# A graph layer on one core: 16 instead of 8 rows per partition, and fewer, larger transfers

## What was changed

R goes from 8 to 16, so there are 4 blocks instead of 8 and neighbouring partitions read adj 512 KB apart instead of 256 KB. x comes in two transfers (a quarter and the rest) instead of four. Only row tile 4 is loaded in halves early; row tiles 5 to 7 come as whole loads. Of the last eight row tiles, the last but one is loaded in thirds instead of halves. The stores on the sync queue become two (three blocks; 14 of the last block's 16 rows per partition) instead of nine. The loops of TensorE and VectorE are shorter or cover more, and GpSimd instead of ScalarE waits for the stores.

```diff
-    R = 8
+    R = 16
...
-    TAIL = [HALVES] * (2 * SLOTS - 1) + [[sum(PIECES[:2]), sum(PIECES[2:4]), PIECES[4], PIECES[5]]]
+    THIRDS = [sum(PIECES[:2]), sum(PIECES[2:4]), sum(PIECES[4:])]
+    TAIL = [HALVES] * (2 * SLOTS - 2) + [THIRDS, THIRDS[:2] + PIECES[4:]]
...
-            for q in range(NQ):
-                sp.dma_start(base[:, q * QB:(q + 1) * QB, :], x_v[:, q * QB:(q + 1) * QB, :]).then_inc(x_loaded[q], 16)
+            sp.dma_start(base[:, 0:QB, :], x_v[:, 0:QB, :]).then_inc(x_loaded[0], 16)
+            sp.dma_start(base[:, QB:NB, :], x_v[:, QB:NB, :]).then_inc(x_loaded[1], 16)
             for r in range(SLOTS):
                 load(0, r)
-            for r in range(SLOTS, 2 * SLOTS):
-
-                slot_used(0, r, NP // 2)
-                load(0, r, 0, HC)
-                slot_used(0, r, NP)
-                load(0, r, HC, N)
-            for r in range(2 * SLOTS, R):
+
+            slot_used(0, SLOTS, NP // 2)
+            sp.dma_start(adj_rows[:, 0, 0:HC], adj_v[0, SLOTS, :, 0:HC]).then_inc(early_loaded, 16)
+            slot_used(0, SLOTS, NP)
+            sp.dma_start(adj_rows[:, 0, HC:N], adj_v[0, SLOTS, :, HC:N]).then_inc(adj_loaded[0], 16)
+            for r in range(SLOTS + 1, R):
                 slot_used(0, r, NP)
                 load(0, r)
...
-            for b in range(NB - 1):
-                sp.wait_ge(out_ready, (b + 1) * R)
-                sp.dma_start(out_v[:, b, :], base[:, b, :]).then_inc(stored, 16)
-            for first, end in ((0, R - 4), (R - 4, R - 2)):
-                sp.wait_ge(out_ready, NT - R + end)
-                sp.dma_start(out_v[:, NB - 1, first * D:end * D],
-                             base[:, NB - 1, first * D:end * D]).then_inc(stored, 16)
+            sp.wait_ge(out_ready, NT - R)
+            sp.dma_start(out_v[:, 0:NB - 1, :], base[:, 0:NB - 1, :]).then_inc(stored, 16)
+            sp.wait_ge(out_ready, NT - 2)
+            sp.dma_start(out_v[:, NB - 1, 0:(R - 2) * D], base[:, NB - 1, 0:(R - 2) * D]).then_inc(stored, 16)
...
-                dve.wait_ge(x_loaded[q], 16)
+                if q < len(x_loaded):
+                    dve.wait_ge(x_loaded[q], 16)
...
-            for k in range(SLOTS):
-                dve.wait_ge(adj_loaded[k], 16)
-                sum_row_tile(0, k)
-            with dve.Fori(1, NI - 2) as i:
+
+            with dve.Fori(0, NI - 2) as i:
                 for k in range(SLOTS):
-
-                    dve.wait_ge(adj_loaded[k], i * 16 + 32)
+                    dve.wait_ge(adj_loaded[k], i * 16 + 16)
                     sum_row_tile(i, k)
...
-            with pe.Fori(0, NI - 1) as i:
-                for k in range(SLOTS):
-                    second_half(i, k)
-                    first_half(i, k + 1)
-            for k in range(SLOTS):
-                second_half(NI - 1, k)
-                if k + 1 < SLOTS:
-                    first_half(NI - 1, k + 1)
+
+            with pe.Fori(0, NT // 2 - 1) as i:
+                second_half(i, 0)
+                first_half(i, 1)
+                second_half(i, 1)
+                first_half(i, 2)
+            second_half(NT // 2 - 1, 0)
+            first_half(NT // 2 - 1, 1)
+            second_half(NT // 2 - 1, 1)
...
+                    if r == SLOTS:
+
+                        act.wait_ge(early_loaded, 16)
                     next_weights(0, r)
...
-            act.wait_ge(stored, 16 * (NB + 3))
```

More of the change, by code:

```diff
@@ L95, in bank @@
             return gram[:, b * BANK:(b + 1) * BANK]
-        x_loaded = [sem(f"x_loaded{q}") for q in range(NQ)]
+        x_loaded = [sem("x_loaded_first"), sem("x_loaded_rest")]
+        early_loaded = sem("early_loaded")
         adj_loaded = [sem(f"adj_loaded{s}") for s in range(SLOTS)]
@@ L127, in _, with load @@
         def _(sp):
-            def load(b, r, first=0, end=N):
-                sp.dma_start(adj_rows[:, r % SLOTS, first:end],
-                             adj_v[b, r, :, first:end]).then_inc(adj_loaded[r % SLOTS], 16)
+            def load(b, r):
+                sp.dma_start(adj_rows[:, r % SLOTS, :], adj_v[b, r, :, :]).then_inc(adj_loaded[r % SLOTS], 16)
             def slot_used(b, r, pieces):
                 sp.wait_ge(gram_used, (b * RB + (r // SLOTS - 1)) * RP + (r % SLOTS * NP + pieces))
-            for q in range(NQ):
-                sp.dma_start(base[:, q * QB:(q + 1) * QB, :], x_v[:, q * QB:(q + 1) * QB, :]).then_inc(x_loaded[q], 16)
+            sp.dma_start(base[:, 0:QB, :], x_v[:, 0:QB, :]).then_inc(x_loaded[0], 16)
+            sp.dma_start(base[:, QB:NB, :], x_v[:, QB:NB, :]).then_inc(x_loaded[1], 16)
             for r in range(SLOTS):
                 load(0, r)
-            for r in range(SLOTS, 2 * SLOTS):
-                slot_used(0, r, NP // 2)
-                load(0, r, 0, HC)
-                slot_used(0, r, NP)
-                load(0, r, HC, N)
-            for r in range(2 * SLOTS, R):
+            slot_used(0, SLOTS, NP // 2)
[3 more added lines that the diff above has]
+            for r in range(SLOTS + 1, R):
                 slot_used(0, r, NP)
@@ L186, in _ @@
                 nc.gpsimd.tensor_tensor(b_q, b_q, h[:, q, :, :], ALU.add).then_inc(base_ready, 1)
+            pool.wait_ge(stored, 16 * 4)
         @block.vector
@@ L327, in buffer_free @@
             def buffer_free(i, m):
-                pe.wait_ge(gram_used, i * RP + (m - 2))
+                pe.wait_ge(gram_used, i * (2 * NP) + (m - 2))
             def second_half(i, k):
@@ L336, in first_half @@
             def first_half(i, k):
-                pe.wait_ge(weights_ready, i * SLOTS + (k + 1))
+                pe.wait_ge(weights_ready, i * 2 + (k + 1))
                 for u in range(NP // 2):
```

## The program it belongs to

```python
h = relu(layernorm(x))                        # over the 64 features
Ax = adj @ h
outer = 0.01 * sum(h * Ax, axis=1, keepdims=True)
out = x + (1.0 - 0.1 * h - outer)
```

## Baseline

| what | value |
|---|---|
| median of 3 runs | 641.41 us (641.26 to 642.32) |
| the profiled execution's own time | 641.59 us |
| its span | 639.7 us |
| VectorE busy | 609.0 us (95%) |
| TensorE matmul busy | 552.2 us (86%) |
| ScalarE busy | 141.8 us (22%) |
| moved by DMA | 272.71 MB, mean 426 GB/s |
| loads of adj of 4096 KB | 52, median 29.4 us from issue to landing |
| loads of adj of 2048 KB | 22, median 24.9 us |

### One profiled run, no edit

One profiled execution on the slowest core, in us unless ns is written; L12 is line 12 of the kernel. 1 busy time (PEld: TensorE's weight loads), 2 busy tenths in 40 slices (PEclk: granted clock), 3 DMA queues, 4 the chain that ended last, 5 costly groups with the idle time before them and its releaser, 6 DMA issues.

```text
span 639.7 us, 7265 instructions
## 1 busy us (share of the span) xinstructions
PE 552.2 (86%) x2112; PEld 374.8 (59%) x2112; DVE 609.0 (95%) x818; ACT 141.8 (22%) x411; POOL 14.5 (2%) x14
## 2 busy tenths in 40 slices
PE   0699999999999988888889889889889888899995
PEld 0566666666666655555556556556556555566663
DVE  7999999999999999999999999999999999999998
ACT  3442212222122212212112122122122122122211
POOL 0071000000000000000000000000000000000000
PEclk9999999999999999999999999999999999999999
DMA  8999999999999999999999999999999999999998
GB/s 350 428 430 431 426 441 428 426 434 432 441 428 428 428 432 434 438 428 428 428 432 438 434 430 426 428 436 434 434 430 426 428 438 432 421 428 430 428 424 328
DMA packets 13911, 272.71 MB, mean 426 GB/s; under 512 B 1744, under 2 KB 2000, under 8 KB 4176
## 3 DMA queue, kind: packets, MB, share of 16 engines
q1 hardware_dynamic: 13616, 272.57, 99.5%
q10 hardware_dynamic: 288, 0.07, 0.0%
HBM read 270.53 MB, written 2.10 MB: 426 GB/s over the span
## 4 chain that ended last, share of the span: by engine, by line
PE 70%; DVE 14%; issue 8%; DMA 6%; DVEq 1%; ACT 0%; SPq 0%
PE gram L295 70%; DVE adj_rows L249 10%; DMA adj_rows<-adj 5%; DVEq L249 1%; DVE h L223 1%; DVE squares L210 1%; DVE total L204 1%; DVE hilo L233 1%; DMA base<-x 1%; DVE hilo L232 0%; DVE h L205 0%; ACT hT L369 0%; DVEq L254 0%; PE gram L307 0%; DVE rstd L218 0%
## 5 line engine op out<-in xcount | busy, mean ns | idle before, releaser
L249 DVE SCALAR_TENSOR_TENSOR adj_rows<-adj_rows,gram 128x1536 f32<-128x1536 f32 (+1 forms) x384 | 578.2, 1572 | 23.3 <-PE gram L295 21.9
L295 PE MATMUL gram<-hT,weights 128*128 128x512 f32 x2048 | 541.1, 406 | 60.2 <-DVE adj_rows L249 57.3
L295 PEld LDWEIGHTS gram<-hT,weights 128*128 128x128 f32 x2048 | 365.3, 188 | 235.0 <-DVE adj_rows L249 164.1
L373 ACT CAST weights<-hT 128x128 fp32r (+1 forms) x64 | 27.4, 428 | 346.5 <-PE gram L295 346.5
L403 ACT ACTIVATE unread<-partial 128x6 f32 (+1 forms) x63 | 13.1, 209 | 111.9 <-DVE adj_rows L249 111.9
L249 DVE DVE_READ_ACCUMULATOR adj_rows<-adj_rows,gram (+1 forms) x384 | 31.8, 83 | 0.0
L307 PE MATMUL gram<-ident,hilo 128*128 128x128 f32 x64 | 11.9, 351 | 22.0 <-DVE hilo L233 21.3
L374 ACT CAST weights<-hT 64x128 fp32r (+1 forms) x64 | 28.6, 447 | 0.7
L375 ACT CAST weights<-hT 64x128 fp32r (+1 forms) x64 | 28.5, 446 | 0.7
L307 PEld LDWEIGHTS gram<-ident,hilo 128*128 128x128 f32 x64 | 9.6, 181 | 24.1 <-issue 17.7
L407 ACT ACTIVATE base<-base,outer (+1 forms) x63 | 22.0, 349 | 7.2
(11 more groups left out here) (19 smaller groups left out, 8.1 us busy)
## 6 DMA issues: line engine op xcount, KB each, us to landing
adj_rows<-adj SPq DMA_DIRECT2D x52, 4096.0 KB, 29.4
adj_rows<-adj SPq DMA_DIRECT2D x22, 2048.0 KB, 24.9
base<-x SPq DMA_DIRECT2D x4, 512.0 KB, 5.9
out<-base SPq DMA_DIRECT2D x7, 256.0 KB, 21.7
adj_rows<-adj SPq DMA_DIRECT2D x1, 1536.0 KB, 26.9
adj_rows<-adj SPq DMA_DIRECT2D x1, 1280.0 KB, 29.7
adj_rows<-adj SPq DMA_DIRECT2D x1, 768.0 KB, 31.0
adj_rows<-adj SPq DMA_DIRECT2D x1, 512.0 KB, 31.9
```

The costliest lines, as they stand in the source:

```text
L249: return nc.vector.scalar_tensor_tensor(out=a, in0=a, scalar=-R_CONST, in1=products, op0=ALU.mult, op1=ALU.mult, accum_out=accum)
L295: ins = nc.tensor.matmul(out_j, weights[:, k % 2, s, :], hT[:, c + j:c + j + BANK], start=(s == 0), stop=(s == 1))
L373: nc.scalar.copy(weights[:, r % 2, 0, :], rows[:, b, r, :])
```

## Timing with the edit

New time over old: 1.0019, so close to no change.

The kernel after took 642.88 us (median of 11 runs, 641.58 to 644.01) against 641.28 us for the kernel before on the same chip (640.93 to 642.32): a ratio of 1.0019, interval 1.0012 to 1.0027. It is slower, by 1.6 us, and the time lies above the forecast range. The traced execution of it, at 641.96 us, is one of its shorter ones.

What follows compares the result with a forecast made beforehand. The prediction took the DMA transfers, about 430 GB/s from 44 to 620 us, as the bound. Sum: 641.4 + 1.0 (gap) - 0.4 (larger packets of x) - 1.7 (tail) = 640.3 us, range 638.4 to 642.4.

Steps and rivals of the forecast that it cites:

- What bounds the kernel: From 44 to 620 us transfers bound at about 430 GB/s: 9.7 us per row tile, against 8.98 us on VectorE.
- The place and the mechanism of the gap: Row tile 5's single load waits for row tile 1, about 55.2 us; earlier transfers last to about 56 us; gap about 1 us.
- The size of the start: At the start, row tiles begin about 1.2 us later; a 1.0 us transfer gap, less 0.4 us for larger packets.
- larger packets of x: At the start, loading x in larger packets should return about 0.4 us.
- The tail: At the end, piece 3 of row tile 62 runs before its last transfer lands, taking 1.7 us off.
- The stride: Adj reads 512 KB apart: taken as neutral; rival: half a per cent slower, adding 3 us, 643.5 us; chance of slower 0.19.

Runs made afterwards that it cites:

- second trace of the kernel after: Trace from running the kernel after again with no edit; traced execution 641.71 us, median 641.71 us against 641.40 us for before, ratio 1.0008.

## Afterwards

### Why the prediction was wrong

**The main cause.** The new start makes the transfers run dry once. x's second part lands later, so VectorE begins the row tiles later (37.40 instead of 35.53 us), and row tile 5, now one whole load, may be issued only when all of row tile 1 is used up, at 55.97 us; by then the earlier loads are nearly through, and DMA falls to 299 GB/s from 56 to 60 us (412 before). The two loads of row tiles 5 and 6 then take 20.7 to 21.1 us together where 19.4 to 19.6 us is usual: a loss of 1.1 to 1.7 us in a kernel whose transfers otherwise run on. Four measurements show that it is these two parts together that cost the time. The new start put alone into the kernel before: 643.07 against 641.40 us, +1.7. x in two transfers alone: 641.64 against 641.43. Whole loads of row tiles 5 to 7 alone: 641.50 against 641.43. And in the kernel after, on one chip: unchanged 643.41 us, with the halves back 641.36, with x in four transfers back 641.69, with before at 641.38. Neither part has a visible cost without the other; only together do they cost. The cost is not the same in every set: in one of three the kernel after took 641.71 against 641.40 us, with the gap in its trace.

**How the gap reaches the end: not shown.** The traces do not follow it there. In the first trace of the kernel after the slowest DMA engine closed row tile 8's load at 98.2 us, beside 98.1 us before: by then nothing was lost at that engine, because x had come in sooner. The 0.95 us by which row tile 55 began later came in further on: from the landing of row tile 20 to that of row tile 23 it took 30.4 us instead of 29.1 us, and VectorE, which had worked without a wait since row tile 1, waits 1.01 us in front of row tile 23; in front of the row tiles behind it the wait is 0.6 to 0.7 us, as before. What the gap does leave in all four traces that have it is in the mean of the 16 engines, which closed row tile 8's load at 97.4 to 97.8 us, and at 95.4 to 96.5 us in the seven traces without it. So the medians show that the two parts together cost the time; that they do it through the gap is argued from its being there in exactly these kernels.

**What bounds the kernel: right.** The prediction read the transfers, at about 430 GB/s from 44 to 620 us, as the bound, and looked for gaps in them and for the work behind the last data. The place and the mechanism of the gap (the load of row tile 5, issued only at the end of row tile 1) were as forecast.

**The size of the start: a step that failed.** The forecast took a delay of VectorE of 1.2 us, a gap of 1 us and 0.4 us back from larger packets of x: 0.6 us net. The delay was 1.87 us, the gap 1.1 to 1.7 us, and the new start put alone into the kernel before, where x's packets stay at 2 KB, cost 1.7 us. The larger packets returned more than forecast: with x in two transfers its last packet came in at 8.0 to 8.1 us in four traces with packets of 4 KB and at 8.9 to 9.2 us in two with 2 KB, and in the first trace of the kernel after row tile 4's load landed 1.0 us earlier than before. That return did not show in the median: with the start of before put back, the kernel after took 641.33 us, before 641.40 us.

**The tail: the other step that failed.** The prediction took 1.7 us off the end, because loading row tile 62 in thirds lets one piece of it run before its last transfer lands. It took the length of the piece and not of the wait. In the kernel before VectorE stood idle for 0.32 us at that landing:

```profile
623.79 1.75 DVE L249 SCALAR_TENSOR_TENSOR adj_rows<-adj_rows,gram 128x1536 f32<-128x1536 f32 x1 [0.32 <-DMA adj_rows<-adj]
```

Nor was 1.7 us to be had from all the waits behind the last whole load together. From the beginning of row tile 55, the last whole load, to that of the last piece VectorE needs 8 * 8.98 + 7.85 = 79.7 us without any wait (8.98 us for a row tile, 7.85 us from the beginning of row tile 63 to its last piece); the kernel before took 636.13 - 555.48 = 80.65 us. So at most 0.95 us was there to be had. Of the six traces with thirds, three in which row tile 55 began late (at 556.4 us or after) needed 0.73 to 0.75 us less than these 80.65 us, and three in which it began at 555.3 to 555.6 us between 0.1 us more and 0.1 us less, because there VectorE caught up with the data again and waited for it (0.31 to 0.67 us at a time). The tail returns some of a delay; it does not shorten a kernel whose transfers are on time, as the 641.33 us with the start of before put back show. Neither error alone leaves the forecast range (up to 642.4 us): with 1.7 us net for the start the sum is 641.4 us, and with 0 to 0.75 us for the tail it is 641.25 to 642.0 us. With both it is 641.3 + 1.7 less 0 to 0.75, 642.25 to 643.0 us; 642.88 us was measured.

**The stride: as forecast neutral, with a rest.** The stride, rows read 512 KB instead of 256 KB apart, was the forecast's strongest way to a slower kernel, by half a per cent. R = 16 alone, put into the kernel before, took 641.28 against 641.40 us, and the kernel after moved 432 GB/s from 320 to 480 us, just as the kernel before. The Trainium skill, "DMA: Bandwidth & Descriptors", section "Latency and other measured facts", gives 207 GB/s per direction for copies between HBM tensors at a row pitch of 512 KiB, and recommends padding the pitch; taken over to these loads, 268 MB at 207 GB/s would be an estimated 1,300 us. The trace shows that it does not carry over to this case: loads into SBUF of 32 KB rows, 512 KB apart, lost nothing that can be seen.

**What stays open.** The same kernel after gave medians of 642.88, 641.71 and 643.41 us in three sets of executions, the last two on different chips, while before stayed between 641.28 and 641.43 us. Its slowest trace loses time in the middle as well: from the landing of row tile 8 to that of row tile 55 its loads took 458.9 us, in the other two traces of it 457.6 and 456.6 us, in the kernel before 456.7 us. Such losses of 0.5 to 1 us fall at different places in different executions, without a change of the work there. In the seven traces with R = 16 this stretch took 457.4 us on average (456.5 to 458.9), in the four with R = 8 456.9 us (456.7 to 457.1). Whether the stride makes them more frequent, or the gap does, was not tried further. They may explain why undoing one part of the start gave back 1.7 to 2.05 us and not only the 1.1 to 1.7 us of the gap, but that is argued, not shown.

### What to carry to other kernels

In a stream through a ring of slots, compare the time at which the next load may be issued with the time at which the loads issued before it run out, for every slot of the first round; a later start and a coarser refill can each be free and cost only together. For a gain at the end, read the length of the wait that goes away, not of the work that moves into it, and first work out how long the engine behind the stream needs from the last whole load on without a single wait: nothing beyond that difference can be won. Two kernels whose profiles agree within half a microsecond can still differ by more in the median, so the traced execution's own time belongs beside its span.

### What was not expected of the hardware

A load is as late as the slowest of the 16 DMA engines, and the others run ahead of it. In the kernel before, in the middle of the stream, the last engine closed a load 1.9 us after the mean of the 16 (row tile 55: 554.8 against 552.9 us); in the second trace of the kernel after, 0.5 us (554.6 against 554.1 us). In the gap the engines that were ahead had to wait and the last one lost less: in that second trace its distance from the mean fell from 1.5 us at row tile 4 to 0.5 us at row tile 5. Summed over all engines its transfers were 1.2 us behind those of before at 440 us, and row tile 55 still began 0.14 us earlier. The Trainium skill, "DMA: Bandwidth & Descriptors", section "Why a DMA increments its semaphore by 16 and not by 1", says that up to 16 engines finish independently and that only the full count means that all data landed; the 16 closing packets of each load agree. So GB/s alone does not tell when a row tile can begin.
